# Merging score matmuls with projection blocks, and one buffer of x rows, in a two-layer graph network

### What does this kernel compute?

```python
h = jnp.maximum(_layernorm(x), 0.0)          # x: (16, 512, 384), adj: (16, 512, 512)
for each of the 2 layers:
    u = jnp.einsum('bid,bjd->bij', h, h) / temper
    delta = softmax(u) * adjacency_matrix
    attn = delta / (sum(delta, -1) + 1e-10)
    hl, hs, hr = h @ wl.T + b_l, h @ ws.T + b_s, h @ wr.T + b_r
    ctx = (attn * upper) @ hl + diag(attn)[..., None] * hs + (attn * lower) @ hr
    h = relu((ctx - mean) / sqrt(var + 1e-12) * g + beta)
return x + h
```

### Which lines change?

In layer 0 (`MERGED`), the scores of tile 0 become four blocks (512 columns instead of 384). For tiles 1 to 3 two blocks of scores and two blocks of projection weights are one matmul of 512 columns, with the same stationary operand; for this, weights and transposed rows lie in one SBUF tensor (`op_hi`, `op_lo`), and a matmul's moving operand steps from one to the other. The remaining seven weight blocks of each such tile are units of 512 and 384 columns. VectorE takes the two weight blocks out of the score bank (`evacuate_beside`), and a mirror now waits for that too, since it writes there. In the very first step, whose scores start before the weights are there, the two blocks are matmuls of their own. In layer 1, tile 0 has four blocks of scores and tiles 1 to 3 have two, and the twelve units of 384 stay. `proj` becomes four tiles wide and takes `hs` in; ScalarE and GpSimd round tiles 1 to 3 in one instruction of 768 columns each. Two buffers of x rows become one, loaded again after the last use.

```diff
+    UNIT_BLOCKS = {(t, k): slice(KB * k, KB * (k + 1)) for t in range(TILES) for k in range(3)}
+    UNIT_BLOCKS.update({(1, 3): slice(2, 6), (2, 3): slice(2, 6), (3, 3): slice(1, 8, 2),
+                        (1, 4): slice(6, 9), (2, 4): slice(6, 9), (3, 4): slice(4, 9, 2)})
+    MERGED = (True, True, False, False)
+    JOINED = [(0, 0), (0, 1), (1, 3), (2, 3), (3, 3), (3, 4), (0, 2), (1, 4), (2, 4)]
-    SCORED = [slice(0, 3), slice(1, 4), slice(2, 4), slice(0, 4, 3)]
-    MIRROR_ORDER = (1, 2, 3, 0)
-    MIRRORED = [[(3, 5)], [(0, 0)], [(0, 1), (1, 2)], [(1, 3), (2, 4)]]
+    SCORED = [slice(0, 4), slice(1, 3), slice(2, 4), slice(1, 4, 2)]
+    SCORED_AT = [slice(0, 4), slice(1, 4, 2), slice(2, 4), slice(1, 4, 2)]
+    BESIDE_AT = [None, slice(0, 3, 2), slice(0, 2), slice(0, 3, 2)]
+    BESIDE = [None, slice(0, 2), slice(0, 2), slice(0, 3, 2)]
+    MIRROR_ORDER = (1, 2, 3)
+    MIRRORED = [None, [(0, 0), (2, 5)], [(0, 1), (1, 3)], [(0, 2), (2, 4)]]
...
+                    products(u_ps[t][:, :].rearrange("p (a b c) -> p a b c", a=2, b=2),
                              [(a_t[0][:, kb, lo:hi], a_t[1][:, kb, lo:hi],
-                               blocks(a_t[0][:, kb, :], which), blocks(a_t[1][:, kb, :], which))
+                               with_scores(t, op_hi, kb), with_scores(t, op_lo, kb))
                               for kb in range(KB)]).then_inc(u_raw, 1)
...
                 def mirror(t):
-                    pe.wait_ge(off_copied, at(it, s, (4, 2, 3, 4)[t], N_OFF))
+                    pe.wait_ge(off_copied, at(it, s, MIRROR_NEEDS[t], N_OFF))
+                    if MERGED[s]:
+                        pe.wait_ge(beside_freed, at(it, s, t, N_X))
...
+                if first and s == 0 and MERGED[s]:
+                    for t in range(1, TILES):
+                        beside(t)
...
                 # ScalarE
-                for t in range(TILES):
-                    copy_off(t)
-                if s in (1, 2):
-                    normalise(s - 1)
+                copy_off(0)
                 if layer == 0:
                     exp(0)
+                copy_off(1)
+                if s in (1, 2):
+                    normalise(s - 1, range(0, 2))
+                copy_off(2)
+                if s in (1, 2):
+                    normalise(s - 1, range(2, TILES))
+                copy_off(3)
...
                 # VectorE
+                def evacuate_beside(t):
+                    dve.wait_ge(off_copied, at(it, s, t + 1, N_OFF))
+                    dve.tensor_tensor(blocks(proj[:, t, 0:W_COLS], BESIDE[t]), blocks(u_ps[t][:, :], BESIDE_AT[t]),
+                                      blocks(bias[:, layer, :], BESIDE[t]), ALU.add).then_inc(beside_freed, 1)
...
                 if layer == 0:
+                    evacuate_beside(1)
+                    evacuate_beside(2)
+                    mask(0)
+                    evacuate_beside(3)
                     evacuate(0, 0)
-                    mask(0)
-                    evacuate(0, 1)
+                    e_low(0)
                     mask(1)
                     mask(2)
-                    evacuate(1, 0)
+                    evacuate(0, 1)
                     mask(3)
...
                 # SyncE, after the stores of graph g
-                    if not last:
-                        sp.dma_start(x_sb[g][:, :, :], rows(x, it * 2 + (2 + g))).then_inc(x_loaded[g], 16)
+                    if not last or g == 0:
+                        sp.dma_start(x_sb[:, :, :], rows(x, it * 2 + (1 + g))).then_inc(x_loaded, 16)
```

More of the change, by code:

```diff
@@ L26, in build_digcn @@
     assert (TILES, layers) == (4, 2)
-    PROJ = [(t, n) for t in range(TILES) for n in range(2)]
-    SELF = [(t, 2) for t in range(TILES)]
-    TURN = [("T", db) for db in range(KB)]
[L43 to L46, removed]
+    W_BLOCKS = 3 * KB
+    W_COLS = W_BLOCKS * P
+    OPS = layers * W_COLS + 2 * n_rows
@@ L47, in build_digcn, with order_of @@
+    P_ORDER = [JOINED if MERGED[s] else PLAIN for s in range(STEPS)]
+    M_BEHIND = [JOINED.index((1, 3)) + 1 if MERGED[s] else 4 for s in range(STEPS)]
+    TURN = [("T", db) for db in range(KB)]
+    def order_of(s):
+        units = [("P", *p) for p in P_ORDER[s]]
+        if s // 2 == 1:
+            units.insert(M_BEHIND[s], ("M",))
+        return units + (TURN if s in (1, 2) else [])
+    ORDERS = [order_of(s) for s in range(STEPS)]
     ROT = 4
     ALL_UNITS = [(s, u) for s in range(STEPS) for u in ORDERS[s]]
-    SCORED = [slice(0, 3), slice(1, 4), slice(2, 4), slice(0, 4, 3)]
@@ L60, in build_digcn @@
+    OFF_BLOCKS = [slice(1, 4), slice(3, 4), slice(3, 4), slice(1, 2)]
+    OFF_AT = [0, 3, 4, 5]
+    MIRROR_ORDER = (1, 2, 3)
+    MIRRORED = [None, [(0, 0), (2, 5)], [(0, 1), (1, 3)], [(0, 2), (2, 4)]]
+    MIRROR_NEEDS = [None, 4, 2, 3]
     EIGHT = (8, 8, 8, 8)
+    FIVE = (5, 5, 5, 5)
     FOUR = (4, 4, 4, 4)
+    THREE = (3, 3, 3, 3)
     ONE = (1, 1, 1, 1)
-    N_P = (12, 12, 12, 12)
+    N_P = tuple(len(P_ORDER[s]) for s in range(STEPS))
+    N_X = tuple(3 if MERGED[s] else 0 for s in range(STEPS))
@@ L93, in build_digcn @@
         adj_sb = [sb(f"adj_{g}", [P, TILES, n_rows]) for g in "ab"]
-        x_sb = [sb(f"x_{g}", [P, TILES, dim]) for g in "ab"]
+        x_sb = sb("x", [P, TILES, dim])
         x_norm = sb("x_norm", [P, TILES, dim])
         z = sb("z", [P, TILES, dim])
-        proj = sb("proj", [P, 2, 2, dim])
+        proj = sb("proj", [P, TILES, W_COLS + 2])
         u_off = sb("u_off", [P, 6 * P])
         xt_sb = sb("xt_sb", [P, KB, n_rows])
-        bias = sb("bias", [P, layers, 3, dim])
+        bias = sb("bias", [P, layers, W_COLS])
         gamma = sb("gamma", [P, dim])
@@ L141, in build_digcn, with w_at, h_at @@
         m_rows = u_off[:, 0:n_rows]
-        ht_f32 = proj[:, :, :, :].rearrange("p a b d -> p (a b d)").rearrange("p (k n) -> p k n", n=n_rows)
+        m_again = u_off[:, n_rows:n_rows + P]
+        m_of_tile_1 = u_off[:, :].rearrange("p (a c) -> p a c", a=2)[:, :, 0:2 * P]
+        ht_f32 = proj[:, 0:KB, 0:n_rows]
+        hs = proj[:, :, 2 * dim:W_COLS + 2]
+        def w_at(layer):
+            return layer * W_COLS
+        def h_at(parity):
+            return layers * W_COLS + parity * n_rows
+        w_hi, w_lo = ([op[:, :, w_at(layer):w_at(layer) + W_COLS] for layer in range(layers)] for op in (op_hi, op_lo))
+        ht_hi, ht_lo = ([op[:, :, h_at(parity):h_at(parity) + n_rows] for parity in range(2)] for op in (op_hi, op_lo))
         u_raw = sem("u_raw")
@@ L192, in build_digcn @@
         xt_scaled = sem("xt_scaled")
-        x_loaded = [sem(f"x_loaded_{g}") for g in "ab"]
+        x_loaded = sem("x_loaded")
         adj_loaded = [sem(f"adj_loaded_{g}") for g in "ab"]
@@ L217, in bank, with p_count, l_and_r @@
             return rot_ps[place(it, s, unit) % ROT]
-        def p_count(t, n):
-            return P_ORDER.index((t, n)) + 1
+        def p_count(s, t, k):
+            return P_ORDER[s].index((t, k)) + 1
+        def l_and_r(s, t):
+            return [p_count(s, t, k) for k in ((3, 4) if t == 3 else (3,))][-1] if MERGED[s] and t > 0 else p_count(s, t, 1)
         def all_pairs(body):
@@ L228, in blocks, with lattice @@
             return columns.rearrange("p (b c) -> p b c", c=P)[:, which, :]
+        def lattice(op, kb, start, *dims):
+            row = op[:, kb, start:start + 1]
+            return bass.AP(row.tensor, row.offset, [row.ap[0], *dims, (1, P)])
         def rows(dram, graph):
@@ L253, in load_bias @@
                 for n, vec in enumerate((bl, br, bs)):
-                    sp.dma_start(bias[:, layer, n, :],
+                    sp.dma_start(bias[:, layer, n * dim:(n + 1) * dim],
                                  vec[layer:layer + 1, :].to_broadcast([P, dim])).then_inc(bias_loaded[layer], 16)
@@ L313, in pair @@
                     sp.wait_ge(w_lo1_done, KB)
-                    sp.dma_start(x_sb[1][:, :, :], rows(x, 1)).then_inc(x_loaded[1], 16)
+                    sp.dma_start(x_sb[:, :, :], rows(x, 0)).then_inc(x_loaded, 16)
                 if not last:
@@ L361, in step @@
                 cur, layer = s % 2, s // 2
[L362 removed]
+                a_t = [ht_hi[cur], ht_lo[cur]]
                 def wait_bank(*unit):
@@ L375, in wait_bank, with scored @@
                         pe.wait_ge(m_copied, at(turn, r, 1, N_M))
+                def scored(t, kb, first_kb, last_kb):
+                    lo, hi = t * P, (t + 1) * P
+                    return products(blocks(u_ps[t][:, :], SCORED_AT[t]),
+                                    [(a_t[0][:, kb, lo:hi], a_t[1][:, kb, lo:hi],
+                                      blocks(a_t[0][:, kb, :], SCORED[t]), blocks(a_t[1][:, kb, :], SCORED[t]))],
+                                    first=first_kb, last=last_kb)
@@ L377, in scores, with with_scores @@
+                def with_scores(t, op, kb):
+                    w_first, h_first = w_at(layer), h_at(cur) + SCORED[t].start * P
+                    apart = h_first - w_first
```

(160 more changed lines are left out.)

101 lines of the change are left out of this document (56 added, 45 removed).

### What does the profiler show before the change?

The page is one execution under the profiler, slowest core; times in us unless marked ns, Lnnn a source line. Parts: engine busy times, 40 slices in busy tenths (PEclk is TensorE's granted clock), DMA queues, the critical chain, the costliest instruction groups (busy, mean ns, idle before and its releaser), DMA issues.

```text
span 1178.0 us, 18565 instructions
## 1 busy us (share of the span) xinstructions
PE 1167.0 (99%) x6998; PEld 1158.1 (98%) x6998; DVE 939.7 (80%) x1872; ACT 495.0 (42%) x1065; POOL 639.4 (54%) x669
## 2 busy tenths in 40 slices
PE   9999999999999999999999999999999999999997
PEld 7999999999999999999999999999999999999997
DVE  6778986689866988769887598876988769875688
ACT  5346433364343543444334443344333454335532
POOL 4685463654635556445555456554475544754347
PEclk9999999999999999999999999999999999999999
DMA  7521312013121131211212112211212113110000
GB/s 245 187 66 55 116 55 81 22 52 117 55 81 37 36 117 55 81 37 62 91 55 81 37 68 85 67 68 37 88 66 81 55 36 113 41 54 1 1 28 27
DMA packets 43481, 80.55 MB, mean 68 GB/s; under 512 B 6912, under 2 KB 24832, under 8 KB 43392
## 3 DMA queue, kind: packets, MB, share of 16 engines
q1 hardware_dynamic: 43104, 78.98, 20.1%
q10 hardware_dynamic: 288, 0.39, 0.1%
HBM read 66.72 MB, written 12.64 MB: 67 GB/s over the span
## 4 chain that ended last, share of the span: by engine, by line
PE 97%; DVE 2%; issue 0%; DMA 0%; ACT 0%; POOL 0%; DVEq 0%
PE rot_ps L344 17%; PE rot_ps L343 17%; PE rot_ps L342 17%; PE u_ps L342 14%; PE u_ps L344 14%; PE u_ps L343 14%; PE rot_ps L405 2%; PE u_ps L398 2%; PE rot_ps L414 1%; DVE xt_sb L670 0%; DMA x_norm<-x_dram 0%; DVE hs L774 0%; DVE z L754 0%; DVE stats L780 0%; DVE x_stats L615 0%
## 5 line engine op out<-in xcount | busy, mean ns | idle before, releaser
L950 POOL TENSOR_TENSOR hw_lo<-proj,hw_hi 128x384 fp32r<-128x384 f32 x256 | 281.6, 1120 | 280.3 <-ACT hw_hi L530 280.3
L342 PE MATMUL rot_ps<-w_hi,ht_hi 128*128 128x384 f32 x1152 | 389.2, 338 | 0.0
L344 PE MATMUL rot_ps<-w_hi,ht_lo 128*128 128x384 f32 x1152 | 385.4, 335 | 0.0
L343 PE MATMUL rot_ps<-w_lo,ht_hi 128*128 128x384 f32 x1152 | 385.2, 334 | 0.0
L343 PEld LDWEIGHTS rot_ps<-w_lo,ht_hi 128*128 128x128 f32 x1152 | 216.5, 188 | 0.0
L342 PEld LDWEIGHTS rot_ps<-w_hi,ht_hi 128*128 128x128 f32 x1152 | 216.5, 188 | 0.0
L344 PEld LDWEIGHTS rot_ps<-w_hi,ht_lo 128*128 128x128 f32 x1152 | 216.2, 188 | 0.0
L505 ACT ACTIVATE u_off<-u_ps 128x128 f32<-128x128 f32 (+1 forms) x128 | 42.5, 332 | 393.7 <-PE u_ps L344 393.5
L717 DVE TENSOR_TENSOR proj<-rot_ps,bias 128x384 f32<-128x384 f32 x256 | 140.1, 550 | 47.4 <-PE rot_ps L344 45.7
L962 POOL TENSOR_TENSOR dg<-et_hi,tri 128x256 fp32r<-128x256 f32 x128 | 113.5, 887 | 94.5 <-PE u_ps L344 94.5
L530 ACT ACTIVATE hw_hi<-proj 128x384 fp32r<-128x384 f32 x256 | 127.9, 520 | 66.0 <-DVE proj L717 66.0
(11 more groups left out here) (89 smaller groups left out, 2038.7 us busy)
## 6 DMA issues: line engine op xcount, KB each, us to landing
out_dram<-z SPq DMA_DIRECT2D x64, 192.0 KB, 1.9
x_norm<-x_dram SPq DMA_DIRECT2D x15, 768.0 KB, 4.3
xt_sb<-x_t_dram SPq DMA_DIRECT2D x15, 768.0 KB, 4.5
adj_a<-adj_t_dram SPq DMA_DIRECT2D x8, 1024.0 KB, 5.4
adj_b<-adj_t_dram SPq DMA_DIRECT2D x8, 1024.0 KB, 5.4
x_norm<-rows_dram SPq DMA_DIRECT2D x15, 512.0 KB, 3.8
x_a<-x_dram SPq DMA_DIRECT2D x8, 768.0 KB, 4.6
x_b<-x_dram SPq DMA_DIRECT2D x8, 768.0 KB, 4.6
```

The source lines that it names most:

```text
L342: pe.matmul(dst, a_hi, b_hi, start=first and m == 0, stop=False)
L343: pe.matmul(dst[:, 0:b_lo.shape[1]], a_hi, b_lo, start=False, stop=False)
L344: done = pe.matmul(dst, a_lo, b_hi, start=False, stop=last and m == n - 1)
L950: pool.tensor_tensor(hw_lo[:, t, n, :], proj[:, t % 2, n, :], hw_hi[:, t, n, 0:dim].bitcast(F32), ALU.subtract).then_inc(hw_lo_done, 1)
```

### How long did it take before?

| | value |
|---|---|
| time, median of 3 | 1180.1 us |
| span of the profiled execution | 1178.0 us |
| PE busy | 1167.0 us (99%) |
| DVE busy | 939.7 us (80%) |
| ACT busy | 495.0 us (42%) |
| POOL busy | 639.4 us (54%) |
| matmuls in the profile | 6998 |
| chain that ended last | PE 97%, DVE 2% |

### What happened to the run time?

New time over old: 1.0139, so slower.

The changed kernel takes 1196.8 us (median of four; 1196.31 to 1196.86) against 1180.3 us in the same session: 1.0139 times as long, 95% interval 1.0124 to 1.0153. It is slower by 16.5 us.

What follows compares the result with a forecast made beforehand. The prediction took TensorE's stream of matmuls to bound the kernel: about 0.3 us saved in each of fifteen layer 0 steps, 4.5 us, with nothing from layer 1 and no stall, gave 1175.6 us, between 1172.8 and 1179.6.

Steps and rivals of the forecast that it cites:

- TensorE bounds the kernel, as it is 99% busy: Whole kernel: TensorE is busy 99% of the span and 97% of the chain of waits, so matmuls set a step's length.
- A step of layer 0 saves 0.3 us, as 512 columns take 227 ns: Layer 0: 27 matmuls fewer, each with a fixed part of 11 ns, save about 0.3 us a step, 4.5 us over fifteen.
- The first step gains nothing: First step: it makes the two blocks apart, so only fifteen steps have the saving of about 0.3 us.
- Layer 1 has the same columns in the same number of matmuls, so it gives nothing: Layer 1: columns and number of matmuls stay the same, so its steps contribute no gain.
- The strongest way to slower is the mirror of tile 3 waiting for VectorE in layer 0: Layer 0 mirror: no stall expected, 0.6 us spare; if 0.5 us late in 16 steps, 1183.6 us; slower had chance 0.10.
- The one buffer of x rows has a whole step to arrive: Loading of x rows: they have a whole step in which to arrive; no cost was given.

### Why was the prediction wrong?

The forecast was 1175.6 us (1172.8 to 1179.6) and the kernel took 1196.8 us, against 1180.3 before.

The main cause: ScalarE's rounding and GpSimd's subtraction of a tile's two projections became one instruction of 768 columns each, in layer 1 too, and while such a GpSimd instruction runs, VectorE's subtractions of two SBUF tensors (`e_low`, four in a step) are held. Put back to halves of 384 columns in layer 1, with all the rest of the change kept, they give 1178.0 us: 18.8 us from these two widths. Made wide in layer 1 of the old kernel, with nothing else changed, they take it from 1180.0 to 1197.9 us.

Point by point (a bank is one of the four PSUM banks that TensorE projects into and VectorE empties; times into a step are of the third pair of graphs):

- *TensorE bounds the kernel, as it is 99% busy.* True of the kernel before, but taken as if it were fixed. In layer 1 VectorE was just in time: it began to empty the last three banks 25.02 us into s = 2, at some 0.5 us each, and the transposes began at 25.17 us, the first four in a bank emptied earlier, the next four in the first of these. There was next to no slack, and an average of 80% busy hid it. The first `e_low` grew from 1.16 to 2.29 us (it takes 0.68 alone), and what changed besides (a start 0.19 us later, shorter and longer waits of the other three) cancelled out: VectorE was late by 1.1 us, and so was TensorE (the twelve transposes of h took 2.45 us instead of 1.33). From the kernel with both widths put back to the changed one, the four `e_low` of s = 2 grow from 4.44 to 5.68 us, and the step from 37.07 to 38.29. In s = 3, which has no transposes, the last `e_low` ended 26.8 us into the step instead of 25.1, and the first nine matmuls of the attention took 2.31 us instead of 1.59.
- *A step of layer 0 saves 0.3 us, as 512 columns take 227 ns.* The mechanism was right and the size near: 228 ns was measured, and the 54 matmuls of 384 columns that stay took 176 ns in the mean instead of 174. A step saved 0.21 us, and fifteen of them 3.2 us where 4.5 were forecast.
- *The first step gains nothing.* It lost 0.8 us: the 27 matmuls of the weight blocks made apart stand behind the scores and wait there for copies out of PSUM (its last 36 matmuls of 256 columns took 5.02 us, where 36 times 119 ns are 4.28; the step took 36.03 us before and 36.84 after).
- *"Layer 1 has the same columns in the same number of matmuls, so it gives nothing."* This is the step that failed: it put layer 1 at nothing, looking at TensorE alone. Layer 1 lost 19.1 us (12.0 in s = 2, 7.1 in s = 3). The diff changed the instructions of ScalarE and GpSimd in every step, not only in the merged ones; the wider ones were described and never costed.
- *The strongest way to slower is the mirror of tile 3 waiting for VectorE in layer 0.* It did not happen. The mirrors came at 9.80 us as worked out, and VectorE was done 0.46 us earlier, where 0.6 was estimated.
- *The one buffer of x rows has a whole step to arrive.* It does: VectorE's last additions of x end 7.7 us after the boundary, as before.

How the two widths work together, in s = 2 of the third pair: VectorE's first `e_low` begins 19.86 us into the step, however ScalarE rounds. ScalarE's two instructions of 384 columns take 0.92 us, and a wide GpSimd instruction that needs both begins 0.06 us behind `e_low`, which runs in 0.68 us; the next two wait (1.87 and 1.56 us). ScalarE's one instruction of 768 columns takes 0.83 us, GpSimd begins 0.09 us ahead of `e_low`, and holds it for nearly its whole 1.84 us. VectorE then empties the second projection of the last tile 1.6 us later into the step, so GpSimd's next wide instruction comes late as well and falls on the last two `e_low`. That is why GpSimd's width costs 7.3 us beside a narrow ScalarE, and 14.3 us beside a wide one. Beside a narrow GpSimd, ScalarE's width makes GpSimd's first half begin 0.09 us ahead of `e_low` instead of 0.42, and `e_low` takes 1.47 us instead of 1.14.

The Trainium skill states a rule for this (SBUF — State Buffer, section "Who interferes with whom"): a VectorE instruction with two SBUF inputs contends with a GpSimd instruction that reads SBUF, whoever issues first keeps the shared interface for its whole instruction, and a VectorE instruction with at most one SBUF input, outside its two-port modes, is not touched. The traces agree: the two-input subtraction takes 0.68 us alone and 2.29 us behind a wide GpSimd instruction, it ends 0.54 us after that instruction, and the additions of the bias to 384 columns, whose other input is in PSUM, keep 0.53 to 0.56 us throughout, also the 57 of the changed kernel that ran wholly within a GpSimd subtraction.

s = 2 takes 38.3 us in some pairs of the changed kernel and 38.9 us in others, and the trace shows what differs. In all 16 steps of layer 1 GpSimd's last wide instruction starts 0.03 us before the third `e_low`. In eight of them `e_low` still runs in 0.68 us and GpSimd takes 2.11; in the other eight GpSimd takes 1.55 us and `e_low` 2.06. In s = 2 the second kind is the longer one.

What stays open: what decides between the two at 0.03 us. The second copy of the maxima was not taken out by itself; that it and the new orders cost layer 1 at most 0.4 us rests on the kernel with both widths put back, which keeps them. The gain of layer 0 with every width of layer 0 at 384 columns was not measured either.

### What carries over to other kernels?

Read a diff by engine as well as by stage: each engine's instructions that change, in every stage, and in each stage the engine that ends last or would if it were 1 us later. Fusing two instructions of an engine that is not the bottleneck is no free gain: it removes a little time of its own (GpSimd 1.55 us instead of two of 1.01, ScalarE 0.83 instead of 0.92) but makes it wait for both inputs, and on GpSimd it lengthens the time that a VectorE instruction with two SBUF inputs can be shut out (the first `e_low` took 2.29 us instead of 1.47). Where two such instructions start within 0.1 us of each other, the loss jumps with tiny shifts, so measure each with the others in place.

### What was not expected of the hardware?

GpSimd's and VectorE's durations in the profile include the time they are held; no idle time shows before the held instruction. A VectorE subtraction `e_low` of 128x512 showed 0.68, 1.04, 1.16, 1.47, 1.89, 2.29 and 2.36 us in these runs, with the same shape and tiles, by what GpSimd did beside it; GpSimd's subtraction of 128x384 showed 0.86 to 1.50 us. The number in a group's row is a mean over these (1029 ns for all `e_low` before, 1184 ns after), so a mean that moves while the shape stays the same is a sign of such a collision. And the order of two starts in the profile does not tell who gets through when they are 0.03 us apart: in the changed kernel GpSimd is shown first in all 16 such cases, and VectorE ran free in 8 of them.
